# Four-layer image kernel: GpSimd's carry between the two ring buffers placed behind the next step's row sums

## The chip, the cores and the metric

The kernel runs on one core of a Trainium2 chip. The metric is the device time of one execution in microseconds, the median of three runs. The profile comes from one more execution, whose own time is given beside them.

## The reference, cut to what matters

The input is x, 8 images of 256 x 256 pixels with 64 channels. Four layers follow, each of the form x = x + layer(group_norm(x)), with 32 groups of two channels over a whole image:

```python
# layer 0: two levels of a wavelet lifting, channel mixing of the deepest bands, inverse lifting, plus a dense product
d = odd - 0.5 * (even + e_next)      # along rows, then along columns, twice
s = even + 0.25 * (d + d_prev)
x = x + gelu(inverse(mixed bands) + norm(x) @ dense + dense_bias)
# layer 1: 16 x 16 Fourier modes, mixed by complex weights, transformed back
x = x + irfft2(rfft2(norm(x))[:16, :16] * W)
# layer 2: nearest of 512 codes for each pixel
x = x + codebook[argmin(distance(norm(x), codebook))]
# layer 3: 3 x 3 convolution with bias, zero padding
x = x + conv3x3(norm(x)) + bias
```

The change lies in the preparation of layer 0: the analysis of an image by rows and columns, and the lifting of its bands.

## The kernel before, in words

An image stays in SBUF (tensor X) through all four layers. The engines' orders are written out by hand, and semaphores tie them together. The images follow one another in a loop; each goes through bands and mixing, layer 0's synthesis, layer 1, layer 2 (the longest) and layer 3, the convolution. While layer 3 of image b runs, the rows of image a = b + 1 are loaded and analysed. This joint stage is `halves_of(a, b)`, which every engine has in its own form; I call it the conv stage. Before the first image it runs as `halves_of(0, None)`, without a convolution (the opening stage), and after the last image as `halves_of(None, b)`, without a next image.

`halves_of` has AHEAD = 36 steps h for 32 halves (an image is cut into 32 groups of 8 rows, "halves", two of which make a chunk). What the engines do for half s in the analysis:

- SP loads the 11 rows of the half into a tile (line 341). In the conv stage there are two such tiles, in SCR.
- GpSimd `row_sums`: L1537 adds two taps into tb, L1541 two others into ta. It waits for the tile, for L1546 two halves earlier, and, at L1541, for the column analysis two halves earlier.
- DVE `low_rows`: L1130 and two L1134 finish the low rows in tb.
- ScalarE `high_rows` (L873) copies them to float16, and GpSimd `rest_rows` (L1546) writes the remainder.
- TensorE `analyse` (L484) multiplies them by the column filter. ScalarE `band_copy` (L885) moves the product into one of two ring buffers, ring[0] and ring[1], a chunk (two halves) in each.
- DVE `chunk_lift(c)`: four lift instructions, L1142, L1146, L1142, L1146, in the ring buffer of chunk c, at the end of the odd step h = 2c + 5. The next chunk's lifts need the last row pairs of this one.
- GpSimd `carry(a, c)` (L1557) copies these last pairs, 256 columns, from ring[c % 2] to the head of the other ring buffer. It waits for chunk c's lifts and for an earlier store of the other buffer. DVE's lifts of chunk c + 1, two steps later, wait for it, and so does ScalarE's next copy into a ring buffer.

Beside these run the convolution's own parts: TensorE's products (L500, L509, L511) and transposes of results (L534), DVE's `residual` (L1214, or L1216 with L1217, which read PSUM and X), `conv_rest` (L1196) in even steps, statistics (L1114), ScalarE's copies (L905, L895, L868), and GpSimd's `conv_edges` (L1565, L1566) in even steps behind L1196.

Of the kernel before, what the change touches and what calls it, by code (L numbers as in the profile page):

```python
# [36 lines left out]
def fused_layers(nc, x, dense, dense_bias, mix_low, mix_high, modes, codes, codes_t, conv, conv_bias,  # L37
# [4 lines left out]
    with ctx:  # L42
# [241 lines left out]
        AHEAD = HALVES + 4  # L284
# [12 lines left out]
        def slot(a, s):  # L297

            return s % 4 if isinstance(a, int) else s % 2

        def tile_count(a, s):

            if isinstance(a, int):
                return 32 * (s // 4 + (8, 9, 1, 1 + s // 31)[s % 4])
            return 544 * a + 32 * (s // 2 + s // 31)

        def past(eng):

            eng.sem_inc(s_past, 1)  # L309
# [1212 lines left out]
        def _(pool):  # L1522
# [3 lines left out]
            def taps(v, r):  # L1526
                return T[v][:, :, r:r + 7:2, :]

            def row_sums(a, s):
                u = s % 2  # L1530
                v = slot(a, s)
                pool.wait_ge(s_tile[v], tile_count(a, s))
                past(pool)
                if s >= 2:
                    pool.wait_ge(s_rl, a * HALVES + s - 1)
                    past(pool)
                pool.tensor_tensor(tb[u], taps(v, 0), taps(v, 4), ALU.add)  # L1537
                if s >= 2:
                    pool.wait_ge(s_wa, a * HALVES + s - 1)
                    past(pool)  # L1540
                pool.tensor_tensor(ta[u], taps(v, 1), taps(v, 3), ALU.add).then_inc(s_padd, 1)  # L1541

            def rest_rows(a, s):
                pool.wait_ge(s_rh, a * HALVES + s + 1)
                past(pool)
                pool.tensor_tensor(rows_lo[s % 2], tb[s % 2].rearrange("p j k c -> p j (k c)"), rows_hi[s % 2],  # L1546
                                  ALU.subtract).then_inc(s_rl, 1)

            def carry(a, c):
                u = c % 2  # L1550
                pool.wait_ge(s_la, a * 70 + 4 * c + 4)
                if c:
                    pool.wait_ge(s_bst[1 - u], 16 * (a * 8 + (c - 1) // 2 + 1))
                else:
                    pool.wait_ge(s_p0, a + 1)
                past(pool)
                pool.tensor_copy(ring[1 - u][:, 0:256], ring[u][:, 512:768]).then_inc(s_pc, 1)  # L1557

            def conv_edges(b, c):
                u = c % 2  # L1560
                pool.wait_ge(s_nl, b * CHUNKS + c + 1)
                past(pool)
                for buf in (NH, NL):

                    pool.tensor_copy(buf[u][:, 0:2, :, :], buf[1 - u][:, 8:10, :, :])  # L1565
                    t = pool.tensor_copy(buf[u][:, 2:10, 1, 0:1], buf[u][:, 2:10, 1, 129:130])  # L1566
                t.then_inc(s_cp, 1)

            def halves_of(a, b):

                for h in range(AHEAD):
                    if a is not None and 0 <= h - 1 < HALVES:
                        row_sums(a, h - 1)
                    if a is not None and 0 <= h - 2 < HALVES:
                        rest_rows(a, h - 2)
                    if b is not None and h % 2 == 0 and 2 <= h // 2 + 1 < CHUNKS:
                        conv_edges(b, h // 2 + 1)
                    if a is not None and h % 2 and 5 <= h < AHEAD - 1:
                        carry(a, (h - 5) // 2)

            halves_of(0, None)
            barrier(pool, 0, 0)

            def image(b, last):
# [59 lines left out]
                conv_edges(b, 0)  # L1644
                conv_edges(b, 1)
                halves_of(None if last else b + 1, b)
                barrier(pool, b + 1, 0)

# [113 lines left out]
```

## Time and profile before

| | us |
|---|---|
| median of 3 runs | 8317.99 (8316.83 to 8324.0) |
| the profiled execution: its time | 8326.51 |
| its span | 8324.7 |
| TensorE busy | 7559.7 (91%) |
| DVE busy | 7074.5 (85%) |
| ScalarE busy | 5798.9 (70%) |
| GpSimd busy | 3280.9 (39%) |

Busy time is an average over stages with different limits, and the granted TensorE clock is 0.935 of full speed over the whole span. What an instruction costs is read from the stage in which it stands. In the rows further on, PE is TensorE, ACT ScalarE, POOL GpSimd, SP the DMA-issuing engine, and SPq an instruction of SP's queue. "L1541" is a line of the kernel. In a timeline, what stands in square brackets is how long the engine sat idle before the instruction, and what released it.

### The profile page before, as it was taken

The page shows a single profiled execution, that of the slowest core. Times are in us where ns is not written, and L with a number is a line of the kernel's source. Part 1 is how long each engine was busy: PE and PEld are TensorE (multiplying, and loading weights), DVE is VectorE, ACT ScalarE, POOL GpSimd, SP SyncE. Part 2 cuts the span into 40 slices and gives each one's busy share as a digit, 9 for nine tenths or more (in the row PEclk, how much of TensorE's full clock was granted, in tenths as well). Part 3 has the DMA queues.
Part 4 walks back from the last instruction along what each step waited for, and adds up shares of the span by engine and source line. Part 5 has one row for each costly group of instructions (what it writes and reads, how often), then busy time and mean ns, then how long its engine had stood idle before and what let it go on. Part 6 is the DMA issues. An engine that isn't in the chain of part 4 may idle for free. (4 is left out here: it accounts for less than half of the span.)

```text
span 8324.7 us, 211241 instructions
## 1 busy us (share of the span) xinstructions
PE 7559.7 (91%) x65616; PEld 3965.3 (48%) x65616; DVE 7074.5 (85%) x15883; ACT 5798.9 (70%) x10018; POOL 3280.9 (39%) x2964
## 2 busy tenths in 40 slices
PE   3789998899988999899988999899998899988999
PEld 2543455434564345633456334563355533555334
DVE  7779897798878988799877998779987799887984
ACT  3669747796477964689546995479945699456982
POOL 5414454144432444324433344324444244542430
PEclk6889999899999999899998999999999899998999
DMA  7100161002600035100451005410053100630002
GB/s 195 59 27 2 43 165 47 23 2 64 168 25 21 2 85 150 41 2 2 101 134 42 2 2 120 114 42 2 2 141 99 37 2 9 151 85 32 1 6 77
DMA packets 1039425, 483.13 MB, mean 58 GB/s; under 512 B 738944, under 2 KB 1004384, under 8 KB 1028192
## 3 DMA queue, kind: packets, MB, share of 16 engines
q1 hardware_dynamic: 1038432, 470.73, 21.5%
q8 instruction: 520, 8.52, 0.4%
q14 instruction: 473, 3.87, 0.2%
HBM read 295.29 MB, written 175.37 MB: 57 GB/s over the span
## 5 line engine op out<-in xcount | busy, mean ns | idle before, releaser
L774 PE MATMUL PS<-score_hi,R 64*128 64x512 f16 x8192 | 1577.5, 384 | 1.2 <-DVE negsharp L1467 1.1
L1052 ACT ACTIVATE SCR<-SCR,negsharp 128x512 fp8e4<-128x512 f32 x2048 | 1330.4, 711 | 0.0
L1467 DVE CUSTOM_DVE_ANT_0 R<-PS,SCR 128x512 f32<-128x512 f32 x2048 | 1320.5, 685 | 11.6 <-PE PS L774 6.1
L1052 ACT ACTIVATE SCR<-R,negsharp 128x512 fp8e4<-128x512 f32 x2048 | 1329.4, 710 | 0.1
L1467 DVE CUSTOM_DVE_ANT_0 SCR<-PS,SCR 128x512 f32<-128x512 f32 x2048 | 1321.4, 685 | 4.7 <-PE PS L774 3.2
L1615 POOL TENSOR_TENSOR R<-X,tiny 128x1024 f16<-128x1024 f32 x240 | 454.6, 1894 | 2059.6 <-PE PS L774 2059.6
L905 ACT ACTIVATE R<-PS 128x512 f32<-128x512 f32 x512 | 305.7, 597 | 1234.4 <-PE PS L534 1207.3
L500 PE MATMUL PS<-R,conv_hi 128*128 128x512 f16 x3072 | 1016.5, 385 | 47.2 <-POOL R L1566 47.2
L1114 DVE BATCH_NORM_STATS2 bnst<-X 128x6 f32<-128x512 f32 x1280 | 847.5, 686 | 15.3 <-ACT X L868 7.7
L804 PE MATMUL PS<-R,code_hi 128*64 128x512 fp8e4 x4096 | 827.0, 400 | 11.6 <-DVE X L1474 11.1
L774 PEld LDWEIGHTS PS<-score_hi,R 64*128 64x128 f16 x8192 | 397.8, 94 | 863.3 <-DVE negsharp L1467 419.0
L804 PE MATMUL PS<-R,code_lo 128*64 128x512 fp8e4 x4096 | 800.6, 387 | 0.0
L774 PE MATMUL PS<-score_lo,R 64*128 64x512 f16 x4096 | 782.2, 379 | 0.0
L790 PE MATMUL PS<-id,SCR 128*128 128x128 f32 x4096 | 680.4, 287 | 22.4 <-ACT SCR L1052 22.4
L1060 ACT ACTIVATE R<-PS 128x512 int32<-128x512 int32 x1024 | 610.4, 596 | 80.0 <-PE PS L790 8.4
L608 PE MATMUL PS<-X,dnf 128*128 (+1 forms) x1024 | 549.8, 619 | 114.8 <-POOL SCR L1595 114.4
L790 PEld LDWEIGHTS PS<-id,SCR 128*128 128x128 f32 x4096 | 431.3, 141 | 465.9 <-issue 436.3
L500 PE MATMUL PS<-R,conv_lo 128*128 128x512 f16 x1536 | 590.8, 385 | 0.0
L1620 POOL TENSOR_TENSOR R<-SCR,R 128x1024 f16<-128x1024 f32 x240 | 513.0, 2138 | 62.7 <-POOL SCR L1616 62.7
L511 PE MATMUL PS<-R,conv_hi 64*64 64x512 f16 x3072 | 513.7, 385 | 0.0
L509 PE MATMUL PS<-R,conv_hi 64*64 64x512 f16 x3072 | 513.6, 385 | 0.0
L804 PEld LDWEIGHTS PS<-R,code_hi 128*64 128x64 f16 x4096 | 227.8, 107 | 556.7 <-issue 439.4
(207 smaller groups left out, 16673.7 us busy)
## 6 DMA issues: line engine op xcount, KB each, us to landing
SCR<-x SPq DMA_DIRECT2D x450, 352.0 KB, 4.5
out<-R SPq DMA_DIRECT2D x256, 512.0 KB, 3.2
R<-mode_halves SPq DMA_DIRECT2D x48, 1024.0 KB, 4.8
row_bands<-SCR SPq DMA_DIRECT2D x120, 256.0 KB, 4.4
R<-row_bands SPq DMA_DIRECT2D x48, 512.0 KB, 6.1
SCR<-mode_halves SPq DMA_DIRECT2D x16, 1024.0 KB, 5.8
R<-x SPq DMA_DIRECT2D x30, 352.0 KB, 4.6
R<-modes SPq DMA_DIRECT2D x8, 1024.0 KB, 8.3
```

The lines of the kernel that those rows point to most:

```text
L500: t = pe.matmul(dst, conv_both[w][0][:, tap, C * j:C * j + P], taken(src, u, slice(0, P), k0 + 1, count, tap, j), start=first and i == 0, ...
L509: pe.matmul(dsts[j][even], conv_both[w][1][C:P, tap, :], taken(src, u, slice(C, P), k0, count, tap, j), start=first[j] and i == 0, stop=la ...
L511: t = pe.matmul(dsts[j][odd], conv_both[w][1][0:C, tap, :], taken(src, u, slice(0, C), k0 + 2, count, tap, j), start=first[j] and i == 0, ...
L608: pe.matmul(bank(m), dnf[:], X[:, ds(at[0], 512)], start=True, stop=False, skip_group_check=True)
L774: t = pe.matmul(bank(2 * (k % 3) + q), left[c % 2][rows, pix], table[rows, :], start=i == 0, stop=i == 2)
L790: t = pe.transpose(bank(6)[:, at:at + P], OH[k % 3][t2], id32[:])
L804: t = pe.matmul(bank(7)[q * C:(q + 1) * C, :], table[:, part, :], ot[:, :, q, :, part], start=part == 0 and table is code_hi, stop=part == ...
L1052: act.activation(OH[k % 3][t2].bitcast(F8), sharp[(2 * k + t2) % 16], ACT.Exp, bias=negsharp[:, k % 8, t2:t2 + 1], scale=-1.0, saturate=Fa ...
L1060: act.activation(OTw[g % 4].bitcast(I32), bank(6).bitcast(I32), ACT.Copy).then_inc(s_tc, 1)
L1114: return dve.bn_stats(bnst[:, at:at + 6] if isinstance(at, int) else bnst[:, ds(at, 6)], src)
L1467: dve.tensor_tensor_reduce(sharp[(2 * k + t2) % 16], bank(2 * (k % 3) + t2), code_bias, -SHARP, FAR, ALU.add, ALU.min, negsharp[:, k % 8, ...
L1620: pool.tensor_tensor(XL[u], XN[u], XH[u], ALU.subtract).then_inc(s_xl, 1)
```

## The change

In GpSimd's `halves_of`, `carry(a, c)` stood at the end of the odd step h = 2c + 5, behind `rest_rows`. It now stands in the even step h = 2c + 6, behind `row_sums(a, h - 1)` and ahead of `rest_rows(a, h - 2)`. The chunks carried are the same, c = 0 to 14, as are all waits inside the functions.

```diff
                 for h in range(AHEAD):
                     if a is not None and 0 <= h - 1 < HALVES:
                         row_sums(a, h - 1)
+                    if a is not None and h % 2 == 0 and 6 <= h < AHEAD:
+                        carry(a, (h - 6) // 2)
                     if a is not None and 0 <= h - 2 < HALVES:
                         rest_rows(a, h - 2)
                     if b is not None and h % 2 == 0 and 2 <= h // 2 + 1 < CHUNKS:
                         conv_edges(b, h // 2 + 1)
-                    if a is not None and h % 2 and 5 <= h < AHEAD - 1:
-                        carry(a, (h - 5) // 2)
```

GpSimd's row in the conv stage, from L1546 of an odd step to the conv edges of the even step behind it, before. What stands in brackets are the semaphores that the instruction waits for; REGISTER_ALU rows count a semaphore's target.

```order
L1546 TENSOR_TENSOR SCR<-SCR 128x512 [waits low_rows_high_copied]
L1551 REGISTER_ALU
L1557 COPY SCR<-SCR 128x256 [waits band_lifting_link,bands_stored1]
L1537 TENSOR_TENSOR SCR<-SCR 128x512 [waits tile_loaded1,low_rows_low_ready]
L1541 TENSOR_TENSOR SCR<-SCR 128x512 [waits columns_analysed]
L1544 REGISTER_ALU
L1546 TENSOR_TENSOR SCR<-SCR 128x512 [waits low_rows_high_copied]
L1561 REGISTER_ALU
L1565 COPY R<-R 128x520 [waits conv_low_ready]
```

The same place in GpSimd's row after the change:

```order
L1546 TENSOR_TENSOR SCR<-SCR 128x512 [waits low_rows_high_copied]
L1537 TENSOR_TENSOR SCR<-SCR 128x512 [waits tile_loaded1,low_rows_low_ready]
L1541 TENSOR_TENSOR SCR<-SCR 128x512 [waits columns_analysed]
L1551 REGISTER_ALU
L1557 COPY SCR<-SCR 128x256 [waits band_lifting_link,bands_stored1]
L1544 REGISTER_ALU
L1546 TENSOR_TENSOR SCR<-SCR 128x512 [waits low_rows_high_copied]
L1561 REGISTER_ALU
L1565 COPY R<-R 128x520 [waits conv_low_ready]
```

The copy L1557 and its wait for the lifts have moved past L1537 and L1541, which now follow the odd step's L1546 with no other wait between than their own. The orders of TensorE, DVE, ScalarE and SP are unchanged.

## Rows read from the trace of the kernel before

**Rows 1.** Windows: us, busy of PE, PEld, DVE, ACT, POOL, then clock, DMA.

```profile
986.00:1255.00 269.00, 264.79 (x2315) 149.98 (x2314) 238.97 (x339) 119.62 (x202) 143.32 (x166) 1.00 0.65 160
...
1300.00:1400.00 100.00, 84.14 (x695) 57.10 (x694) 81.71 (x154) 74.25 (x136) 46.97 (x58) 0.91 0.06 22
```

**Rows 2.** Waits, 1035 to 1220: total us, times, longest.

```profile
DVE SCR L1130 <- POOL SCR L1541: 6.7, 11, 0.9
...
DVE R L1214 <- PE PS L511: 1.6, 10, 0.2
```

**Rows 3.** Timeline of DVE over one pair: start us, us, instruction.

```profile
1107.10 0.76 DVE L1216 SCALAR_TENSOR_TENSOR R<-PS,bias,X 64x512 f32<-64x512 f32 x1
...
1109.85 0.74 DVE L1214 SCALAR_TENSOR_TENSOR SCR<-PS,bias,X 128x512 f32<-128x512 f32 x1
1111.17 0.69 DVE L1130 SCALAR_TENSOR_TENSOR SCR<-SCR 128x512 f32<-128x512 f32 x1 [0.58 <-POOL SCR L1541]
1112.02 1.48 DVE L1134 SCALAR_TENSOR_TENSOR SCR<-SCR 128x256 f32<-128x256 f32 x2 [0.15 <-DVE SCR L1130]
1113.42 0.41 DVE L1142 TENSOR_TENSOR SCR<-SCR 128x256 f32<-128x256 f32 x1
...
1115.25 0.75 DVE L1216 SCALAR_TENSOR_TENSOR SCR<-PS,bias,X 64x512 f32<-64x512 f32 x1
...
1118.24 0.75 DVE L1214 SCALAR_TENSOR_TENSOR R<-PS,bias,X 128x512 f32<-128x512 f32 x1 [0.16 <-PE PS L511]
...
1119.75 1.76 DVE L1134 SCALAR_TENSOR_TENSOR SCR<-SCR 128x256 f32<-128x256 f32 x2 [0.15 <-DVE SCR L1130]
1121.43 2.47 DVE L1196 SCALAR_TENSOR_TENSOR R<-X,tiny,R 128x1024 f16<-128x1024 f32 x2
1123.93 0.75 DVE L1216 SCALAR_TENSOR_TENSOR R<-PS,bias,X 64x512 f32<-64x512 f32 x1
```

**Rows 4.** Timeline of GpSimd over the same pair.

```profile
1109.87 1.27 POOL L1541 TENSOR_TENSOR SCR<-SCR 128x512 f32<-128x512 f32 x1
1111.65 1.23 POOL L1546 TENSOR_TENSOR SCR<-SCR 128x512 f16<-128x512 f32 x1 [0.52 <-ACT SCR L873]
1115.46 0.40 POOL L1557 COPY SCR<-SCR 128x256 f32<-128x256 f32 x1 [2.58 <-DVE SCR L1146]
1115.82 1.28 POOL L1537 TENSOR_TENSOR SCR<-SCR 128x512 f32<-128x512 f32 x1
...
1120.07 1.16 POOL L1546 TENSOR_TENSOR SCR<-SCR 128x512 f16<-128x512 f32 x1 [1.75 <-ACT SCR L873]
```

**Rows 5.** Timeline of TensorE over the same pair.

```profile
1113.37 0.60 PE L484 MATMUL PS<-SCR,wan 128*128 128x256 f16 x4
...
1118.00 0.66 PE L534 MATMUL PS<-id,SCR 128*128 128x128 f32 x4
```

**Rows 6.** Timeline of GpSimd and DVE in step 3, without a carry.

```profile
1012.06 1.27 POOL L1537 TENSOR_TENSOR SCR<-SCR 128x512 f32<-128x512 f32 x1 [0.18 <-POOL SCR L1546]
1013.29 1.45 POOL L1541 TENSOR_TENSOR SCR<-SCR 128x512 f32<-128x512 f32 x1
...
1011.02 2.60 DVE L1134 SCALAR_TENSOR_TENSOR SCR<-SCR 128x256 f32<-128x256 f32 x2 [0.15 <-DVE SCR L1130]
```

**Rows 7.** Timeline of GpSimd and DVE around 1246, step 31.

```profile
1246.49 1.45 POOL L1546 TENSOR_TENSOR SCR<-SCR 128x512 f16<-128x512 f32 x1 [4.58 <-ACT SCR L873]
...
1246.16 0.76 DVE L1134 SCALAR_TENSOR_TENSOR SCR<-SCR 128x256 f32<-128x256 f32 x2 [0.15 <-DVE SCR L1130]
1246.84 1.38 DVE L1142 TENSOR_TENSOR SCR<-SCR 128x256 f32<-128x256 f32 x1
```

**Rows 8.** Loads into the tiles: SP's queue, then line 341, 1000 to 1230.

```profile
1105.49 1.81 SPq L341 DMA_DIRECT2D SCR<-x  x2
...
DMA to landing us min/median/max: 3.6/4.5/5.4
```

**Rows 9.** Waits of DVE, 0 to 260.

```profile
DVE SCR L1130 <- POOL SCR L1541: 28.9, 15, 2.8
```

## The prediction

> **What bounds the kernel now.** I read the windows first, then the waits of one stage, then three engines' timelines through one repeat of it.
>
> The edit touches GpSimd's part of the conv stage, in which the next image's rows are analysed beside the convolution of the present one. [rows 1] shows this stage for the first image: 269 us from 986 to 1255, TensorE busy 264.79, DVE 238.97, at full granted clock. It comes seven times with carries in it (images 1 to 7 are prepared there), and once more before the first image without a convolution (the opening stage). The last conv stage prepares no image and has no carry.
>
> In a steady stretch of the conv stage [rows 2] no engine's wait stands on TensorE: it runs without a gap. DVE's waits there are 6.7 us in 11 times for GpSimd's row sums (L1541) and 1.6 us in 10 times for TensorE (L511). A pair of steps has one of each, so DVE is only just not the bound: that is what the reader should see.
>
> One pair in DVE's timeline [rows 3]: an odd step starts at 1107.10 (L1216), the even one at 1115.25, the next odd one at 1123.93. That is 16.83 us. Its pieces without waits are:
> - residual halves and block statistics, 1107.10 to 1109.85: 2.75 us, in each step.
> - second residual and first low-row instruction, 1118.24 to 1119.75: 1.51 us, in each step.
> - the two L1134: 0.68 us from start to start when nothing disturbs them (1246.16 to 1246.84, [rows 7]), in each step.
> - odd step: four lifts, 1113.42 to 1115.25: 1.83 us. Even step: two L1196, 1121.43 to 1123.93: 2.50 us.
>
> Sum: 2 x (2.75 + 1.51 + 0.68) + 1.83 + 2.50 = 14.21 us. The other 2.62 us are: 0.65 waiting for the row sums (L1214 takes 1.51 - 0.85 = 0.66, so from 1110.51 to 1111.17), 0.72 and 1.00 by which the L1134 pairs take 1.40 and 1.68 instead of 0.68, and 0.24 for TensorE before 1118.24. So DVE's real cushion against TensorE is 0.24 us in 16.83, plus about 1.1 us once: L1217 ends near 1116.8, and the transpose that needs it starts at 1118.00 [rows 5].
>
> The stretched L1134 pairs matter most. Each has a GpSimd L1546 beside it [rows 4], at 1111.65 and 1120.07, and that GpSimd instruction keeps its 1.16 to 1.23 us, while DVE stands. L1134 reads two SBUF operands. L1216, L1214 (one operand from PSUM) and L1114 (one operand) keep their times beside GpSimd's row sums: at 1115.82 to about 1118.3 those run beside L1216, L1217 and the statistics, and the 2.75 us piece is the same as it was in the odd step. The lifts L1142 and L1146 also read two SBUF operands. One of them did meet GpSimd: L1142 at 1246.84 took 1.38 us instead of 0.41, next to L1546 at 1246.49 [rows 7].
>
> The Trainium skill says the same of this case, and it speaks against the edit: "SBUF — State Buffer", section "Who interferes with whom", has the pair of ports that the two engines share as an exclusive lock, taken by a VectorE instruction with two SBUF inputs against a GpSimd instruction that reads SBUF, not by one with a single SBUF input; the later one waits to the other's end. By that rule every row sum that falls among the lifts is paid in full. The trace agrees, with 1.38 us for that lift, and L1546 isn't stretched while DVE stands beside it. If the two only shared speed, four lifts of 0.42 us at half speed would lose 1.7 us a pair, less 0.24: 143 us over the 98 pairs of step 3 below, not 235.
>
> **The change part by part.** No instruction is added or removed, DVE's, ScalarE's, TensorE's and SP's orders are the same, and GpSimd issues no DMA. In GpSimd's row, carry c (L1557) stood between L1546 of rows 2c+3 and the row sums (L1537, L1541) of step 2c+5's data; now it stands behind those sums.
>
> 1. The carry itself. It waits for the lifts of chunk c. They end at 1115.2 and it runs at 1115.46, 0.40 us [rows 4]. Behind the sums it would be ready at about the same moment. DVE wants it two steps later (chunk c+1), ScalarE's ring copy too. Cost 0. Queued behind it is L1546 of the even step, not due before 1120.07. If the carry came 2 us later, still nothing would wait.
>
> 2. The row sums start as soon as L1546 is done, at about 1113.1 instead of 1115.82. Their tile must have landed: its load is issued at 1105.49 and lands 3.6 to 5.4 us later [rows 8], with the second half of it by about 1112. L1541 wants the column analysis behind L1546 (L484, at 1113.37, 0.60 long [rows 5]): there at 1114. DVE needs these sums only at 1118.9, and had them at 1118.3. Gain in the conv stage: none, as no wait stood there (the one L1130 wait a pair is in the odd step, for sums behind the conv edges, which don't move).
>
> 3. What they now meet. From 1112.9 to 1115.2 DVE runs the second L1134 and the four lifts. The trace has a precedent in the same stage: in step 3, where there is no carry, GpSimd runs L1546, L1537, L1541 back to back [rows 6]. There L1134's pair took 2.60 us, not 1.48: the first waited for L1546, the second for L1537, at 1013.3, and L1541 went on to 1014.7 with its 1.45 us. That step had no lifts that L1541 could hold; from step 5 on there are four.
>
> By hand, with the odd step's start at 0 and DVE late enough that TensorE waits for it: the transpose starts at 1.65 (L1217's end and 0.1), L1546 may start 2.07 later (1118.00 to 1120.07, [rows 4, 5]), and GpSimd is free at 4.04. L1546 runs to 5.2, L1130 to 5.85, L1537 to 7.05, first L1134 to 7.35, L1541 to 8.6, second L1134 to 8.95, lifts to 10.8. The even step: L1130 at 3.41, L1546 4.05 to 5.2, L1134 to 5.9, L1196 to 8.4. Pair: 10.8 + 8.4 = 19.2 us, against TensorE's 16.83. So 2.4 us a pair more, which is two GpSimd instructions of 1.23 (1012.06 to 1013.29, [rows 6]) less what was cushion. Bounds of this piece: 0 (no conflict), and 2 x 1.45 = 2.9 us more if every sum is also stretched as in [rows 6].
>
> Carry c has row sums ahead of it while 2c + 5 is at most 31: 14 pairs, in 7 stages. 7 x 14 x 2.4 = 235 us. The first cushion gives back 7 x 1.1 = 8 us.
>
> 4. The opening stage. DVE waits 28.9 us in 15 times for the row sums there [rows 9], some 1.9 us a pair, because the sums stand behind the carry. That wait goes. The same two instructions then fall among the same lifts: -1.9 + 2.45 = +0.6 a pair, 14 pairs: +8 us. Bounds: -28 (no conflict) and +2.45 x 14 = +34.
>
> Sum: 235 - 8 + 8 = +235 us on the profiled execution's 8326.5, 8561.5. It was 8.5 us above the median of the runs (8318.0), so **8553 us**.
>
> TensorE would be busy 16.83 of 19.2 us, 88%. A stretch with 84% busy [rows 1] has 0.91 of the clock. 16.83 / 0.91 = 18.5 us still hides below 19.2, so I add nothing for it.
>
> **The rivals.**
> - *One sum in two counts.* DVE's instructions stand back to back, and one of GpSimd's two could be kept out until the lifts are over. For: the lifts last 1.83 us only. Against: L1546 at 1246.49 got in between L1134 and L1142, and L1537 between the two L1134 of [rows 6]. Then 1.23 - 0.24 = 0.99 a pair: 97 - 8, and 14 x (1.23 - 1.9) = -9 in the opening: +80, 8398 us.
> - *Faster.* If the lifts are not held by row sums, GpSimd's earlier sums cost nothing, the conv stage stays at TensorE's 16.83 us, and the opening loses its wait of 28 us: 8290 us. It decides by the lifts' duration: below 0.24 us of stretch a pair this side wins. For: 28.9 us of wait are there. Against: the 1.38 us of one lift, and [rows 6].
> - *The move is idle.* The tile or the column analysis comes so late that the sums start after the lifts, as before. Then 8318 us. Against: tile by 1112, analysis by 1114.
> - *Worse.* DVE's longer steps also put L1546 against L1196 and stretch the sums (2.9 a pair), or the granted clock falls below 16.83 / 19.2 = 0.88: (19.7 - 16.83) x 98 = 281, 8600 us and above.
>
> **How the numbers follow.** Forecast 74%, one sum 9%, worse 8%, idle 4%, faster 5%. The range reaches from 8450, above the one-sum case, to 8605, the stretched sums included; outside are the rivals on the low side and the clock. What a measurement of this kernel can tell from no change is 0.2%, 17 us: faster 0.05, same 0.05, slower 0.90.
>
> **What would show it.** Right: L1142 and L1146 with a mean well above 0.42 us in the conv stage, L1134's pair at 2.6 us in odd steps, the carry straight behind L1541, a pair near 19.2 us, and TensorE's transposes (L534) waiting for DVE's L1217, which they don't in the steady stretch now. The L1130 wait of the opening falls below 5 us. Wrong: lifts at 0.42 us, or a stretch of conv stage that stays at 269 us.

## The result and the profile after

The changed kernel takes 8473.32 us (median of 4 runs, 8464.12 to 8485.86), the kernel before 8320.99 in the same comparison. The ratio is 1.0183, with a 95% interval from 1.0165 to 1.0201: 152 us slower. 8553 was forecast, 235 us slower.

I measure a conv stage on DVE from L1506 (behind the first conv_rest) to L1275 (the last instruction of `halves_of`). The first lines of those two instructions' pages, before and after, give start times for images 1 to 7 of 984.4 to 1266.1, 1998.0 to 2279.8 and so on. Before, a stage takes 281.5 to 282.9 us, after 304.2 to 305.4 us: in sum 1974 and 2133 us. The profiled execution as a whole loses the same 159 us, 8326.5 to 8485.9, because two smaller differences cancel: the opening ends 5.3 us earlier (L1275 at 244.4, not 249.7), and what stands between and behind the stages takes 6 us more.

The waits of the changed kernel, 1035 to 1220 (total us, times, longest), beside [rows 2]:

```profile
POOL SCR L1557 <- DVE SCR L1146: 21.8, 10, 2.3
PE PS L534 <- DVE SCR L1217: 15.7, 10, 1.9
...
DVE SCR L1130 <- POOL SCR L1541: 6.3, 10, 0.9
```

TensorE now waits for DVE's residual once a pair (15.7 us in 10 times), and DVE's own wait for TensorE (L511) is gone: the bound has passed from TensorE to DVE. DVE's timeline over one pair after the change, which answers to [rows 3]:

```profile
1106.97 0.75 DVE L1216 SCALAR_TENSOR_TENSOR R<-PS,bias,X 64x512 f32<-64x512 f32 x1
...
1109.73 0.74 DVE L1214 SCALAR_TENSOR_TENSOR SCR<-PS,bias,X 128x512 f32<-128x512 f32 x1
1111.05 1.63 DVE L1130 SCALAR_TENSOR_TENSOR SCR<-SCR 128x512 f32<-128x512 f32 x1 [0.59 <-POOL SCR L1541]
1112.84 2.67 DVE L1134 SCALAR_TENSOR_TENSOR SCR<-SCR 128x256 f32<-128x256 f32 x2 [0.15 <-DVE SCR L1130]
1115.43 0.41 DVE L1142 TENSOR_TENSOR SCR<-SCR 128x256 f32<-128x256 f32 x1
...
1117.25 0.75 DVE L1216 SCALAR_TENSOR_TENSOR SCR<-PS,bias,X 64x512 f32<-64x512 f32 x1
...
1121.48 1.49 DVE L1134 SCALAR_TENSOR_TENSOR SCR<-SCR 128x256 f32<-128x256 f32 x2 [0.15 <-DVE SCR L1130]
1122.89 2.47 DVE L1196 SCALAR_TENSOR_TENSOR R<-X,tiny,R 128x1024 f16<-128x1024 f32 x2
1125.39 0.75 DVE L1216 SCALAR_TENSOR_TENSOR R<-PS,bias,X 64x512 f32<-64x512 f32 x1
```

GpSimd over the same pair, which answers to [rows 4]:

```profile
1110.97 1.16 POOL L1546 TENSOR_TENSOR SCR<-SCR 128x512 f16<-128x512 f32 x1
1112.32 1.49 POOL L1537 TENSOR_TENSOR SCR<-SCR 128x512 f32<-128x512 f32 x1 [0.18 <-POOL SCR L1546]
1113.77 1.45 POOL L1541 TENSOR_TENSOR SCR<-SCR 128x512 f32<-128x512 f32 x1
1117.47 0.40 POOL L1557 COPY SCR<-SCR 128x256 f32<-128x256 f32 x1 [2.24 <-DVE SCR L1146]
1120.95 1.40 POOL L1546 TENSOR_TENSOR SCR<-SCR 128x512 f16<-128x512 f32 x1 [3.09 <-ACT SCR L873]
```

The pair is 1106.97 to 1125.39, 18.42 us, where [rows 3] has 16.83. Three DVE instructions in the odd step are held, one by each of three GpSimd instructions: L1130 by L1546 (1.63 us instead of 0.69), the first L1134 by L1537, the second by L1541 (from the first L1134's start to the first lift's are 2.59 us, against 1.40). In the kernel before, L1546 alone held one DVE instruction there. The lift behind them has its old 0.41 us. The ledger, from start to start: +0.94 at L1130, +1.19 at the odd L1134 pair, -0.27 at the even one (1.41 against 1.68), -0.24 for the wait for TensorE that is gone, nothing at the wait for the sums. That is +1.62 (the two pairs differ by 1.59), and 98 pairs of it are 159 us. As an average this holds too: a stage is 22.7 us longer, 1.62 for each of its 14 carries. It isn't the same in each pair. In the first stage the last pair took 14.44 us before and takes 17.14 now, so there the loss is 2.7 us.

### The profile page after: what moved, and what is told of

It reads as the page before. It is cut to its first block and busy times, and to the rows that moved or that the text cites. A ratio compares the mean times of both kernels' runs of the same rounds, so it can differ in the third digit from the quotient of the medians.

```text
span 8484.1 us, 211241 instructions
## 1 busy us (share of the span) xinstructions
PE 7575.6 (89%) x65616; PEld 3972.9 (47%) x65616; DVE 7272.7 (86%) x15883; ACT 5800.1 (68%) x10018; POOL 3329.3 (39%) x2964
## 5 line engine op out<-in xcount | busy, mean ns | idle before, releaser
L1546 POOL TENSOR_TENSOR SCR<-SCR 128x512 f16<-128x512 f32 x256 | 332.7, 1300 | 506.7 <-ACT SCR L873 506.7
L511 PE MATMUL PS<-R,conv_hi 64*64 64x512 f16 x3072 | 515.1, 386 | 0.0
```

The costliest lines, as they stand in the source:

```text
L511: t = pe.matmul(dsts[j][odd], conv_both[w][1][0:C, tap, :], taken(src, u, slice(0, C), k0 + 2, count, tap, j), start=first[j] and i == 0, ...
```

## The experiments

Two theories stand against each other. Theory L: GpSimd's row sums and DVE's instructions with two SBUF operands exclude each other, and with the sums ahead of the carry they run beside such instructions and no longer beside the residuals. Theory Q: the carry's own later place is what costs. "Before" below is the kernel before in the same comparison.

**The move in the opening stage alone.**

```diff
-                    if a is not None and h % 2 == 0 and 6 <= h < AHEAD:
+                    if a is not None and b is None and h % 2 == 0 and 6 <= h < AHEAD:
                         carry(a, (h - 6) // 2)
...
+                    if a is not None and b is not None and h % 2 and 5 <= h < AHEAD - 1:
+                        carry(a, (h - 5) // 2)
```

> The carry is moved in the opening stage alone; the conv stages keep the old order. Both theories below are about the conv stage, this run sizes the opening. In the trace after the change the opening's last statistics (L1125) came 5.4 us earlier than before (235.2 against 240.6). If that is the move's doing, the same 5 us show in this profile, the conv stages keep 281.8 us each from L1506 to L1275, and the time is 8316, not to be told from before by the timed runs. If those 5 us were the run's own, L1125 stands at 240.6 again.

Measured: 8314.45 us against 8312.79, ratio 1.0 (0.9991 to 1.0009). L1125, the opening's last statistics, stands at 235.4, as in the changed kernel (235.2). All five kernels with the new order in the opening have it between 233.8 and 236.6, and the three with the old order (the kernel before, the next run, and the kernel before with less work on DVE) at 240.6, 239.2 and 237.6. So the opening gains some 4 us, with single profiles 1 to 7 us apart, and the whole time doesn't show it. DVE's wait there, beside [rows 9]:

```profile
DVE SCR L1130 <- POOL SCR L1541: 2.8, 1, 2.8
```

**The move in the conv stages alone.** The same edit with `b is None` and `b is not None` exchanged.

> The carry is moved in the seven conv stages alone. If the price lies there whole: each stage 304.5 us instead of 281.8 from L1506 to L1275, 7 x 22.7 = 159 us more, 8480. If a part comes from what stands between the stages: less than 150 us more.

Measured: 8475.55 against 8312.79, ratio 1.0194 (1.0178 to 1.0209). The stages take 303.8 to 305.3 us. In sum that is 157 us more than before: the whole loss lies in the conv stages.

**The sums gated by the lifts.** The carry keeps its new place; the sums ahead of it first wait for what the carry waits for.

```diff
                 for h in range(AHEAD):
+                    if a is not None and h % 2 == 0 and 6 <= h < AHEAD:
+                        pool.wait_ge(s_la, a * 70 + 4 * ((h - 6) // 2) + 4)
+                        past(pool)
                     if a is not None and 0 <= h - 1 < HALVES:
                         row_sums(a, h - 1)
```

> The order after the change, but the row sums that now stand ahead of the carry wait for the lifts of DVE first, as the carry does. Theory L (exclusion: GpSimd's row sums run beside DVE's two-operand instructions and hold them up): the sums fall beside the residuals again, a pair is 16.83 us, the time is 8321 within 0.2%. Theory Q (the place of the carry: it comes 2.5 us later, and L1546, the ring copy and the next lifts behind it): the carry is as late as after the change, so the time stays near 8473.

Measured: 8306.0 against 8312.79, ratio 0.9991 (0.9981 to 1.0002). The conv stages take 281.6 to 282.9 us, as before. The last lift on DVE, then GpSimd's timeline:

```profile
1104.46 0.43 DVE L1146 SCALAR_TENSOR_TENSOR SCR<-SCR 128x256 f32<-128x256 f32 x1
...
1101.33 1.24 POOL L1546 TENSOR_TENSOR SCR<-SCR 128x512 f16<-128x512 f32 x1 [0.51 <-ACT SCR L873]
1105.26 1.27 POOL L1537 TENSOR_TENSOR SCR<-SCR 128x512 f32<-128x512 f32 x1 [2.69 <-DVE SCR L1146]
1106.49 1.28 POOL L1541 TENSOR_TENSOR SCR<-SCR 128x512 f32<-128x512 f32 x1
1107.71 0.40 POOL L1557 COPY SCR<-SCR 128x256 f32<-128x256 f32 x1
```

The carry comes 2.8 us after the lifts, which end at 1104.9. In the changed kernel it comes 0.25 us after them. So here it is later still, and nothing is lost: theory Q falls. The order may stay as changed. What costs is the time at which the sums run.

**The carry between the two sums.** Only L1537 runs ahead of the lifts' end.

```diff
                 pool.tensor_tensor(tb[u], taps(v, 0), taps(v, 4), ALU.add)
+                if between is not None:
+                    carry(a, between)
```

> The carry stands between the two row sums, so that one of the two (L1537) runs early and L1541 behind the carry. Theory L: one GpSimd instruction less beside DVE's pair of L1134, which costs 1.2 to 1.4 us of 1.59 a pair: a pair at 17.1 us, 98 x 0.3 = +30, about 8350. Theory Q: the carry is only one sum late, about half of the loss, 8400.

Measured: 8378.07 against 8312.79, ratio 1.0068 (1.0053 to 1.0083). That is 28 us above the 8350 of theory L's forecast and 22 below the 8400 of theory Q's, so the time alone doesn't choose between them. DVE's timeline of a pair:

```profile
1106.54 0.75 DVE L1216 SCALAR_TENSOR_TENSOR R<-PS,bias,X 64x512 f32<-64x512 f32 x1
...
1112.41 1.59 DVE L1134 SCALAR_TENSOR_TENSOR SCR<-SCR 128x256 f32<-128x256 f32 x2 [0.15 <-DVE SCR L1130]
1113.92 0.41 DVE L1142 TENSOR_TENSOR SCR<-SCR 128x256 f32<-128x256 f32 x1
...
1123.89 0.75 DVE L1216 SCALAR_TENSOR_TENSOR R<-PS,bias,X 64x512 f32<-64x512 f32 x1
```

The pair takes 17.35 us. The two L1134 are down from 2.67 to 1.59: one GpSimd instruction fewer takes 1.07 us off a pair, as theory L has it, but less than the 1.2 to 1.4 expected. 0.52 x 98 = 51 us are left. The profiled executions differ by 52 us (8378.29 and 8326.51), the medians by 65.

**Fills instead of sums.** In the conv stages, the two sums ahead of a carry are left out, and fills with a constant stand in their place. The kernel's output is then not that of the layers; only its time is of use.

```diff
+                if blank:
+                    pool.memset(tb[u], 1.0)
+                else:
+                    pool.tensor_tensor(tb[u], taps(v, 0), taps(v, 4), ALU.add)
```

and the same for `ta[u]`.

> The kernel after the change, but the two row sums that stand ahead of a carry are, in the conv stages, two fills of the same tiles with a constant, which write SBUF and read nothing (the sums themselves are left out). Theory L (GpSimd's reads and DVE's second operand exclude each other): L1134's odd pair takes 0.76 us plus what L1546 costs it, a pair is 16.83 us again, time 8321. Theory W (any GpSimd instruction beside DVE's slows it, by its writes or by its being there): the stretch stays, the time stays above 8400.

Measured: 8314.21 against 8310.18, ratio 1.0001 (0.999 to 1.0012). The conv stages take 281.6 to 283.2 us. GpSimd's and DVE's timelines:

```profile
1104.55 1.25 POOL L1552 TENSOR_TENSOR SCR<-SCR 128x512 f16<-128x512 f32 x1 [0.50 <-ACT SCR L873]
1105.95 0.53 POOL L1538 MEMSET SCR<- 128x512 f32 x1 [0.15 <-POOL SCR L1552]
1107.02 0.53 POOL L1545 MEMSET SCR<- 128x512 f32 x1 [0.54 <-PE PS L484]
...
1104.93 1.48 DVE L1134 SCALAR_TENSOR_TENSOR SCR<-SCR 128x256 f32<-128x256 f32 x2 [0.15 <-DVE SCR L1130]
1106.33 0.41 DVE L1142 TENSOR_TENSOR SCR<-SCR 128x256 f32<-128x256 f32 x1
1106.78 0.42 DVE L1146 SCALAR_TENSOR_TENSOR SCR<-SCR 128x256 f32<-128x256 f32 x1
1107.24 0.42 DVE L1142 TENSOR_TENSOR SCR<-SCR 128x256 f32<-128x256 f32 x1
```

The fill at 1107.02 ends at 1107.55, within L1146 and L1142, and neither it nor they are stretched. A fill is also shorter (0.53 against 1.27 us), but one that held a lift would still show in its 0.42 us. So it is GpSimd's reading of SBUF that holds DVE, and not its writing or its being there. The Trainium skill ("SBUF — State Buffer", "Who interferes with whom") says that a DVE instruction with two SBUF inputs contends with a GpSimd instruction that reads SBUF and not with one that only writes it. The trace agrees: 0.42 us beside a fill, 1.49 beside a sum in the next run.

**A third sum.** Between the two sums stands a third of the same taps, into a spare float16 tile, in the conv stages.

```diff
+                if again:
+                    pool.tensor_tensor(spare, taps(v, 1), taps(v, 3), ALU.add)
                 pool.tensor_tensor(ta[u], taps(v, 1), taps(v, 3), ALU.add).then_inc(s_padd, 1)
```

> The kernel after the change, with a third sum of the same taps into a spare tile between the two ahead of a carry, in the conv stages. Theory L: it holds one more DVE instruction (the first lift, L1142) for its length: 1.1 to 1.25 us a pair more, 98 pairs, +108 to +122 on 8473, 8590. If instead the row sums cost only while the two L1134 are there and the lifts hold their ground: within 20 us of 8473.

Measured: 8590.31 against 8310.18, ratio 1.0336 (1.0319 to 1.0353): 117 us above the changed kernel's 8473. The profiled executions are 116 us apart, and the seven stages 116.5: 16.6 us a stage, 1.19 a pair. DVE's timeline:

```profile
1104.43 2.67 DVE L1135 SCALAR_TENSOR_TENSOR SCR<-SCR 128x256 f32<-128x256 f32 x2 [0.15 <-DVE SCR L1131]
1107.03 1.49 DVE L1143 TENSOR_TENSOR SCR<-SCR 128x256 f32<-128x256 f32 x1
1108.56 0.42 DVE L1147 SCALAR_TENSOR_TENSOR SCR<-SCR 128x256 f32<-128x256 f32 x1
```

(lines are one further down in this kernel). The first lift is held now. A lift of 0.4 us doesn't hold its ground against a sum; in the changed kernel it was merely the fourth in a row of which three had a GpSimd instruction to meet. Other pairs of this kernel go differently. In the one with L1215 at 1121.87 DVE has waited 0.74 us for TensorE, L1131 comes ahead of GpSimd's L1549, and each of the four lifts takes 1.38 to 1.42 us, one for each of four GpSimd instructions. Its pairs with a third sum are 19.2 to 20.0 us long, the last of a stage 18.3.

**Less work on DVE, in the kernel after and in the one before.** The second L1196, which writes half of the convolution's remainder operand, is left out from chunk 2 on.

```diff
-                for i in range(2):
+                for i in range(2 if c < 2 else 1):
                     at = 2048 * c + 1024 * i
```

> The kernel after the change, with the second of the two L1196 left out from chunk 2 on (half of the remainder operand isn't written). If DVE's row is the bound of the conv stage now, its pair falls from 18.42 by 1.25 to 17.17 us: 98 x 1.25 = 122 us less than 8473, 8351, still 33 us above before, because TensorE's 16.83 lie below. If the bound is GpSimd's row or a wait behind it: no such gain.

Measured: 8398.83 against 8310.18, ratio 1.0117 (1.0096 to 1.0137), so 74 us less than the changed kernel, not 122. Its stages take 291.4 to 292.5 us, 13 less, and the pair 17.42 (1108.53 to 1125.95), 1.00 less:

```profile
1101.40 0.75 DVE L1214 SCALAR_TENSOR_TENSOR SCR<-PS,bias,X 128x512 f32<-128x512 f32 x1 [0.52 <-PE PS L511]
1102.14 0.69 DVE L1130 SCALAR_TENSOR_TENSOR SCR<-SCR 128x512 f32<-128x512 f32 x1
1102.98 1.73 DVE L1134 SCALAR_TENSOR_TENSOR SCR<-SCR 128x256 f32<-128x256 f32 x2 [0.15 <-DVE SCR L1130]
1104.63 1.53 DVE L1142 TENSOR_TENSOR SCR<-SCR 128x256 f32<-128x256 f32 x1
1106.19 1.38 DVE L1146 SCALAR_TENSOR_TENSOR SCR<-SCR 128x256 f32<-128x256 f32 x1
```

DVE is earlier, waits 0.52 us for TensorE where it waited 0.59 us for the sums, gets L1130 through ahead of L1546, and the sums now hold the first two lifts. The even step is 1.20 us shorter (6.94, not 8.14), as L1196 is left out there, and the odd one 0.20 longer (10.48, not 10.28), because more of it is held. So DVE's row was the bound, and what is missing from the 1.25 us comes from the new order of the encounters.

> The same L1196 left out of the kernel before. TensorE bounds its conv stage at 16.83 us a pair, with 0.24 us of cushion for DVE: nothing gained, 8321 within 0.2%. If DVE had been the bound before too: 122 us less.

Measured: 8328.84 against 8310.18, ratio 1.0025 (1.0015 to 1.0035). The conv stages keep 281.5 to 283.2 us, so DVE didn't bound them before, as expected. The timed runs come out 19 us slower, which the profiled execution, with 8324.67 us against 8326.51 before, doesn't show. The difference goes with the granted TensorE clock: it averages 0.935 of full speed in the ten runs of this kernel and 0.939 in the 19 of the kernel before, while both profiled executions had 0.935. Why it was lower in these runs stays open. In the same way the profiled executions of the previous run and of the changed kernel differ by 92 us, which is the seven times 13 us of the stages, and the medians by 74.

**The gated kernel again, and with the carry behind L1546.**

> The gated kernel once more, to see whether it beats the kernel before. In its first profile the opening's last statistics stood at 230.6 us against 240.6 before, while the wait for the row sums was 26.6 us against 28.9; the carry (0.40 us) no longer stands between the lifts and the sums for which DVE waits. If that is the mechanism: again 8 to 10 us less in the opening, conv stages unchanged, 8303 to 8313, a ratio of 0.999. If the 10 us were chance: a ratio of 1.000 and L1125 at 240.

> As the gated kernel, with the carry one place further back, behind L1546. In the opening L1546 comes 0.36 us sooner and the column analysis behind it. If the opening hangs on GpSimd's chain of sums and remainder: up to 14 x 0.36 = 5 us less than the gated kernel there. If it is the total of what GpSimd and DVE's two-operand instructions hold of each other: nothing further. Conv stages unchanged in both cases.

Measured: gated again 8306.28 against 8310.15, ratio 0.9994 (0.9985 to 1.0003); later carry 8307.67, ratio 0.9995 (0.9986 to 1.0004). L1125 of the opening stands at 231.5 and 232.2, after 230.6 in the first gated run. The old order in the opening had 237.6 to 240.6. So the gated order gains 5 to 10 us in the opening each time. The reason expected, that the carry's 0.4 us no longer stands between the lifts and the sums, gives only 2.3 us of it (DVE's wait for the sums goes from 28.9 to 26.6). The larger part is that one GpSimd instruction fewer meets DVE in a pair. With the carry behind the sums L1546 starts later, L1130 gets ahead of it, and the 32 L1130 take 32.4 us in place of 42.6. With the carry behind L1546 they keep their time (43.2), and the 64 L1134 take 52.0 us in place of 62.7. DVE's longer waits for ScalarE (8.6 and 10.5 us, not 6.2) give a part back. In the whole time this is 0.1%, and none of the three intervals excludes 1: a version that beats the kernel before is possible and not shown. A place further back brings nothing more.

## Why the prediction was right or wrong

The mechanism was right, and its price too high. The profiled execution lost 159 us, not 235, and the measured 8473 us lie 80 below the forecast and 23 above the lower end of the range. The term that was mis-sized is the 2.4 us a pair.

- *DVE's cushion of 0.24 us and TensorE as the bound.* Right. With one L1196 less the conv stages of the kernel before don't move, and in the changed kernel TensorE waits for L1217, 1.6 us a pair.
- *Which instructions meet which.* Right. The fills, which read nothing, bring the time of before back; the third sum adds 1.19 us a pair, in the range of 1.1 to 1.25 expected.
- *The price of a pair.* Here the sum went wrong: 2.4 us were put in, 1.62 came. The order of the instructions in my hand schedule was right, the times were not. From the odd step's start I had L1546, L1130, L1537, L1541 end at 5.2, 5.85, 7.05 and 8.6, and the lifts start at 8.95; the rows show 5.16, 5.71, 6.84, 8.25 and 8.46. Each time the turn passes from one engine to the other I had added nearly a DVE instruction's full duration (0.65 us for L1130, 0.3 to 0.35 for L1134) to GpSimd's. It passes sooner: L1537 and L1541 are 1.45 us from start to start where an undisturbed sum takes 1.23. So a whole L1134 between them costs the pair 0.2. Over the odd step that is 0.5 us. In the even step it is 0.26 us (the two L1196 start at 5.64, not 5.9). 0.78 us x 98 pairs are 76 us, and 235 - 76 = 159, the 159 us measured.
- *The first cushion*, 8 us given back: not seen as such; the stages' sum is met without it.
- *The opening stage.* Wrong in sign: +8 us forecast, -5 measured (some -4 over all kernels with the one order or the other there). DVE's wait for the sums went from 28.9 to 2.8 us, as forecast. What came for it was put at 34 us, and is less. Up to L1125 the 64 L1134 take 83.8 us in sum, not 62.7. The eight L1111 (2048 columns each, one in every fourth half), which the prediction didn't count, are now all held, each by 1.07 us; before and after:

```profile
L1111 DVE SCALAR_TENSOR_TENSOR R<-R x8: 2278/2280/3354, 35.9 to 229.6; 128x2048 f16<-128x2048 f32 x8
L1111 DVE SCALAR_TENSOR_TENSOR R<-R x8: 3351/3354/3356, 34.3 to 225.6; 128x2048 f16<-128x2048 f32 x8
```

  (nanoseconds, least, median and most.) One of them was held before too, so that is 7.5 us, and +28.6 with the L1134. Against it stands a second term that was left out: the L1130 used to run into L1546 in full (1.62 us) in many steps and now take 1.14 there, in sum 35.7 us, not 42.6. So -26.1 + 28.6 - 6.9 = -4.4.
- *What would show it.* I named lifts well above 0.42 us as the sign of being right and lifts at 0.42 as the sign of being wrong. In the steady pair they kept 0.41 to 0.43 us, and over the seven stages 27 of 434 were held, against 7 before. My own schedule had put all three encounters ahead of the lifts, so this sign contradicted it. The carry, named as standing straight behind L1541, comes 2.24 us after it, since it waits for the lifts. The signs that did show were the two L1134 at 2.67 us, TensorE's wait for L1217 and the 2.8 us of wait in the opening, and beside them L1130, which wasn't named.
- *The clock.* The granted clock is 0.935 over the whole span, before and after, and 1.00 from 1035 to 1220 in both, where TensorE is busy for 185.00 of 185 us before and 169.25 after: nothing to add, as forecast.
- *Rivals.* "Faster" and "idle" are out by the result, "one sum in two" by the timelines, where both sums hold an instruction, and by the third sum. Of "worse" one half came: the sums are stretched to 1.49 and 1.45 us. That doesn't lengthen the pair beyond 19.2 us, and the clock didn't fall. 8473 lies near the 8461 that equal sharing of speed would have given, but not by that mechanism: with shared speed an L1134 beside a sum would take twice its 0.41 us, and the two take 1.25 and 1.49.

## What to carry to other kernels

An instruction of GpSimd that reads SBUF has a price that depends on what stands beside it on DVE. In this kernel it was nothing beside residuals from PSUM (0.75 us) and statistics (1.29 us for two), and over 1 us each beside instructions with two SBUF operands. The whole time pays it only where DVE has no cushion left. An edit that lets idle GpSimd start earlier is to be checked for what it then overlaps, and a wait that looks idle may be what keeps GpSimd clear of DVE. If the earlier order is wanted, the sums can be gated by the end of the DVE group: that took the whole loss away here.

## What the runs showed of the hardware

When both engines have a row of such instructions, they take turns, one for one: from 1110.97 to 1115.5 in the changed kernel L1546, L1130, L1537, L1134, L1541, L1134. This holds even though a sum is 1.23 us long and an L1134 0.34 us from start to start. Each short DVE instruction then lasts as long as a whole sum, up to the number of sums, while GpSimd loses 0.2 us for each. A long DVE instruction pays about the same once: L1111 went from 2.28 to 3.35 us, the same 1.07. That speaks for few and long DVE instructions in such a place; no run here tries it. And a fill by GpSimd (0.53 us) ran beside the same DVE instructions with no stretch on either.
